# A ring of six row-chunk buffers from which only four are kept in flight from row tile 46 on

## The edit

From row tile 46 (`SHORT_AT`, chunk 184) on, the issue of a chunk waits for the sum of the chunk four places ahead of it, where it waited for the one six places ahead. The buffers stay where they are: `chunk_of` still puts chunk n in slot n modulo 6. Chunks up to row tile 45 are issued as before. The pieces of the last row tile go by the place of the chunk they are cut from.

```diff
 CHUNK_SLOTS = 6
+SHORT_AT = FIRST_CHUNK[FT - 10]
+SHORT_RING = 4
...
                 if n >= CHUNK_SLOTS:
 
-                    before = (PIECE_PLACES[n - PIECES_AT][0] if n >= PIECES_AT else n) - CHUNK_SLOTS
+                    before = (PIECE_PLACES[n - PIECES_AT][0] if n >= PIECES_AT else n) - (
+                        SHORT_RING if n >= SHORT_AT else CHUNK_SLOTS)
                     sp.wait_ge(act_summed if before % 2 else dve_summed, before // 2 + 1)
```

## The computation

```python
# x (8192, 256), adj (8192, 8192), W (256, 256), b (256,), all float32
h = jnp.maximum(_layernorm(x, axis=-1), 0.0)
adj_hat = adj + jnp.eye(adj.shape[0], dtype=adj.dtype)
d = 1.0 / jnp.sqrt(adj_hat.sum(axis=1))
norm_adj = d[:, None] * adj_hat * d[None, :]
h = norm_adj @ h
return x + (h @ W.T + b)
```

## Baseline

| | |
|---|---|
| median of 3 runs | 848.31 us (848.06 to 850.8) |
| the profiled execution's own time | 848.01 us |
| its span, slowest core (core 3) | 845.9 us |
| spans of the 8 cores | 835.6 to 845.9 us |
| PE, DVE, ACT, POOL busy | 42%, 40%, 31%, 38% |
| queue of the loads (q1), share of 16 engines' span | 97.8% |
| HBM read | 277.09 MB, 329 GB/s over the span |

### Its profile

One profiled execution on the slowest core, in us unless ns is written; L12 is line 12 of the kernel. 1 busy time (PEld: TensorE's weight loads), 2 busy tenths in 40 slices (PEclk: granted clock), 3 DMA queues, 4 the chain that ended last, 5 costly groups with the idle time before them and its releaser, 6 DMA issues.

```text
span 845.9 us, 2989 instructions; the slowest of 8 cores (835.6 to 845.9 us)
## 1 busy us (share of the span) xinstructions
PE 357.1 (42%) x618; PEld 154.7 (18%) x618; DVE 336.6 (40%) x477; ACT 258.8 (31%) x296; POOL 320.9 (38%) x403
## 2 busy tenths in 40 slices
PE   0352252243234422424334354335252425698646
PEld 0111021111011110111111111112121202243434
DVE  3234244234244343444334334334443444443545
ACT  1323223222232232233223333333333234433432
POOL 6453553542634374475642244134323422120000
PEclk9866666666765756757867775767667676799978
DMA  9999999999999999999999999999999999999993
GB/s 278 335 338 338 338 337 337 336 336 340 336 340 339 339 325 341 337 335 336 340 337 337 341 336 335 338 342 336 334 339 336 336 335 330 337 334 338 325 317 116
DMA packets 39332, 278.34 MB, mean 329 GB/s; under 512 B 4369, under 2 KB 4754, under 8 KB 5778
## 3 DMA queue, kind: packets, MB, share of 16 engines
q1 hardware_dynamic: 39314, 278.15, 97.8%
HBM read 277.09 MB, written 1.05 MB: 329 GB/s over the span
## 4 chain that ended last, share of the span: by engine, by line
DMA 86%; ACT 5%; issue 4%; DVE 2%; POOL 2%; PE 1%; SPq 0%; DVEq 0%; POOLq 0%
DMA chunk<-adj_rows 86%; ACT chunk L348 5%; DVE parts L413 1%; PE banks L534 1%; POOL lane_sums L312 1%; POOL lane_sums L311 1%; PE banks L521 0%; DVE x_own L465 0%; POOL h_own L296 0%; POOL root L336 0%; SPq L239 0%; DVE newton_row L419 0%; POOL rstd L270 0%; DVE stats L400 0%; DVE scale L434 0%
## 5 line engine op out<-in xcount | busy, mean ns | idle before, releaser
L475 PE MATMUL banks<-t_tiles,dh 128*128 128x512 f32 x416 | 295.5, 876 | 456.1 <-ACT dh L380 456.1
L413 DVE TENSOR_REDUCE parts<-chunk 128x1 f32<-128x2048 f32 (+1 forms) x114 | 256.4, 2249 | 270.4 <-DMA chunk<-adj_rows 270.4
L348 ACT ACTIVATE chunk<-chunk 128x2048 f32<-128x2048 f32 (+1 forms) x113 | 213.7, 1891 | 446.0 <-DMA chunk<-adj_rows 446.0
L475 PEld LDWEIGHTS banks<-t_tiles,dh 128*128 128x128 f32 x416 | 114.9, 290 | 635.0 <-issue 635.0
L336 POOL TENSOR_TENSOR root<-total,minus_half 128x1 f32<-128x1 f32 x56 | 31.0, 554 | 326.0 <-DVE total L458 325.7
L458 DVE TENSOR_REDUCE total<-parts 128x1 f32<-128x5 f32 (+1 forms) x56 | 8.9, 158 | 151.8 <-ACT chunk L348 151.7
L311 POOL TENSOR_TENSOR lane_sums<-lane_sums,t_tiles 128x1024 f32<-128x1024 f32 x28 | 65.6, 2342 | 8.3 <-DMA t_tiles<-adj_cols 7.8
L312 POOL TENSOR_TENSOR lane_sums<-lane_sums,t_tiles 128x1024 f32<-128x1024 f32 x28 | 65.7, 2345 | 2.2
L296 POOL TENSOR_SCALAR x_ring<-x_ring,meanvar 128x256 f32<-128x256 f32 x56 | 63.7, 1146 | 2.9
L291 POOL TENSOR_SCALAR var_eps<-meanvar 128x2 f32<-128x2 f32 x32 | 7.3, 228 | 150.7 <-DVE meanvar L404 150.5
L380 ACT ACTIVATE dh<-x_ring,scale 128x256 f32<-128x256 f32 x52 | 26.4, 508 | 119.8 <-DVE scale L434 119.8
(11 more groups left out here) (47 smaller groups left out, 109.1 us busy)
## 6 DMA issues: line engine op xcount, KB each, us to landing
chunk<-adj_rows SPq DMA_DIRECT2D x222, 1024.0 KB, 19.6
t_tiles<-adj_cols SPq DMA_DIRECT2D x28, 1024.0 KB, 20.3
x_ring<-x_rows SPq DMA_DIRECT2D x7, 1024.0 KB, 23.0
t_own<-adj_cols SPq DMA_DIRECT2D x4, 1024.0 KB, 22.4
chunk<-adj_rows SPq DMA_DIRECT2D x3, 512.0 KB, 13.5
x_own<-x_rows SPq DMA_DIRECT2D x1, 1024.0 KB, 26.1
out_rows<-x_own SPq DMA_DIRECT2D x3, 256.0 KB, 3.4
chunk<-adj_rows SPq DMA_DIRECT2D x1, 320.0 KB, 13.9
```

What stands on the lines that cost most here:

```text
L348: nc.scalar.activation(rows, rows, ACT.Copy, accum_out=parts[:, tile, i:i + 1]).then_inc(act_summed, 1)
L413: nc.vector.tensor_reduce(parts[:, tile, i:i + 1], chunk_of(n), AX, ALU.add).then_inc(dve_summed, 1)
L475: last = nc.tensor.matmul(m_ps[:, IH * f + k, :], features[:, P * f:P * f + P], t_of(tile)[:, BANK * k:BANK * k + BANK], start=start, stop ...
```

## Timing with the edit

The kernel needs nearly the same time, 0.2% more.

The changed kernel took 849.54 us (median of 20 runs, 847.94 to 851.73), the kernel before 848.29 us (20 runs, 847.16 to 850.8). The ratio is 1.002 with a 95% interval of 1.0013 to 1.0027: about 1.7 us slower by the ratio (the medians differ by 1.25 us), clear of noise and inside 0.3%. The profiled execution took 850.63 us, its slowest core (core 5) spans 848.5 us, and the eight cores 844.4 to 848.5 us.

The account below looks back on a forecast made before the run. The prediction took the rows of adj arriving by DMA, at 334 to 336 GB/s, to bound the kernel. It summed 848.3 + 0, with a few tenths for starved engines at tile 52, to 848.5 us, range 846.5 to 852.5.

Parts of the forecast that it names:

- no effect beyond 0.3%: Whole kernel: time within 0.3% of before, chance 0.62; faster by over 0.3% 0.13, slower by over 0.3% 0.25.
- The sum of the turnover: Chunk stream, last 41 or so transfers: four slots at 3.13 us each turn over in 12.5 us, at the same rate.
- the late sums: Every fourth sum, after VectorE's total and scale, starts up to about 1.5 us late, leaving 8.7 us from issue to landing.
- The few tenths that the forecast set aside for starved engines at row tile 52: VectorE's longer detour (two copies) at tile 52 takes one to two us of reserve; a few tenths added for starved engines.
- The last chunk of the chain: End of the stream: last chunk lands near 824 us as before, with the tail of about 20 us untouched.
- the first transition: At the switch to four slots the queue only drains from six chunks to four; nothing lost on the path.
- The strongest counter-case: Sixteen DMA engines over 5.6 us apart, leading ones idle each round: 0.2 us on each of 41 chunks, about 856 us.
- the 5.6 us of reserve in the forecast: Four-slot queue: a chunk's issue comes about 5.6 us before the DMA engines run out of earlier work.

## Looking back

### Why the prediction was right, and which step of it failed

The forecast was 848.5 us, with no effect beyond 0.3% as the likeliest case. Measured were 849.54 us against 848.29 us, ratio 1.002 (1.0013 to 1.0027), and on two other chips 1.0003 (0.9994 to 1.0011) and 0.9999 (0.999 to 1.0008). The main cause of this near-zero outcome is that four chunks in flight are enough to keep the DMA stream practically at full rate. A kernel that ran four deep for 44 row tiles took 835.0 us against 834.68 on the same chip, 0.08% more (interval -0.01 to 0.17%), and where its queue held chunks alone, in 664 to 686 us, its core 5 moved 341 GB/s where a kernel six deep up to there moved 343. The stream of `adj` sets the end, no byte of it was added, and its rate held.

**The sum of the turnover was right.** It said that four slots turn over in 12.5 us. Less the sum of 2.0 to 2.3 us this leaves 10.2 to 10.5 us from issue to landing, and 8.7 us by the forecast where VectorE starts its sum 1.5 us late. The changed kernel showed a median of 10.3 us and a minimum of 8.9 us on core 5. The forecast also said that the late sums would still leave a reserve. At four deep they did. At three deep they did not: core 5 moved 321 GB/s in 740 to 780 us where four deep moved 342, and the kernel took 842.46 us against 834.68 us. The few tenths that the forecast set aside for starved engines at row tile 52 do not show: from 738 to 816 us no 6 us of the changed kernel has a mean share under 0.99. The last chunk of the chain was to land near 824 us as before; it landed at 825.2 us.

**The step that failed: "the first transition only lets the queue drain from six chunks to four, nothing is then lost on the path".** It counted the queue in whole chunks as they land, as if the sixteen engines moved together. They do not. In the kernel before the first engine landed its part of a chunk 9.1 us ahead of the last one, three chunks' worth of stream. When the queue held one issue back for 9.5 us at row tile 46, the leading engines ran dry: DMA share 0.51 and 0.56 on core 5 in 702 to 708 us, 0.77 on the mean of the cores, and about 3.7 us of stream lost in 690 to 762 us, half of it as idle time and half as a low rate right behind.

**The strongest counter-case was half right.** It named just this, engines that run apart by more than 5.6 us, but had them idle in every round and put the time at about 856 us. It came once. The pause itself pulls the engines together: behind it they landed a chunk 3.1 us apart, and still only 4.3 us where six slots were used again right behind one pause. Both are under the 5.6 us of reserve in the forecast, so a four-deep queue keeps every engine supplied from then on. A limit on the queue also limits how far an engine can lead: where the queue was four deep from row tile 12 on, the engines were 3.5 us apart at row tiles 44 and 45, and 5.6 to 9.1 us in the kernels still six deep there.

**Why a hole of 3 us or more did not cost 3 us.** With one wait alone, and six slots again right behind it, the same hole came (share 0.39 and 0.59 on core 4, 3.1 us of stream on the mean) and the kernel took 848.47 us against 848.25 us, ratio 1.0005 (0.9995 to 1.0016). What idles in the hole are the engines that were ahead, and the end waits for the last engine. The landing times show it: over the nine chunks across the step the first part of a chunk took 32.9 us with the one wait and 33.4 us with the change, against 28.4 us before; the last part took 29.3 and 28.8 us against 27.8. The last engine loses 1.0 to 1.4 us, not 3 to 4. In the kernel before, the leading engines idle at the end of the stream instead, where the last piece's first and last engine were 6.8 us apart; with the change they were 3.0 us apart. The lead is spent in the middle or at the end. These are single profiles, and no run varied the lead alone.

**What stays open.** The 0.2% of the first measurement was not met again. In its profiles the last engine loses 1.0 us across the step and 2.5 us more behind it: from the first chunk of row tile 48 to the last piece it takes 98.3 us, and 95.8 us in the kernel before. On a chip of 837 us it is 95.4 us with the change and 95.9 us with six slots again from row tile 51 on, so the second loss is not a steady price of four slots, and its cause is not known. As a time of the whole kernel the 0.2% is larger than what one wait cost on a chip of the same 848 us, but the two intervals overlap (1.0013 to 1.0027 and 0.9995 to 1.0016). On the chips of 837 us neither the change nor parts of it cost anything that can be measured. Whether the rest belongs to chips on which the engines run further apart, or to the first comparison, no run here shows.

### What to carry to other kernels

Count the reserve of a DMA ring per engine, not per transfer: the buffers in flight have to cover the time to free one, and the lead of the first of the sixteen engines over the last. A drop in the share or the rate in one stretch is not yet a loss at the end; where the last engine sets the end, engines that were ahead can idle at a small price (here 1.0 to 1.4 us of 3 to 4). The landing times of the last part, chunk by chunk, tell the two apart. And a sudden step in depth shows a hole that the steady depth does not have, so look at the rate well behind it before blaming the depth.

### What the runs showed of the hardware

- The sixteen DMA engines of a core drift apart under a deep queue, to 9.1 us between the first and the last part of one 1 MB chunk in the first profile, and between 5.6 and 8.4 us in the six-deep kernels on the other runs at row tiles 44 and 45. A shorter queue bounds it: 2.7 to 3.5 us at four deep, 1.5 us at three deep.
- A DMA share of 1.0 is not full rate. Behind the hole the changed kernel's eight cores showed a mean share of 1.00 at 288 GB/s in 708 to 714 us, against 341 GB/s at the same share before. The DMA packets, of the same mean size, took 404 ns on the mean in place of 342; why is not known from these runs.
- The kernel before took 848.3, 834.7 and 837.3 us on different chips, a spread of 1.6%, eight times the effect studied here.
